# Transposing and copying out the row maxima two score pieces earlier in a differential attention kernel

### Which function is being tuned?

```python
A1 = jnp.einsum('bhqd,bhkd->bhqk', Q1, K1) * scaling
A2 = jnp.einsum('bhqd,bhkd->bhqk', Q2, K2) * scaling
A1 = jnp.where(causal, A1, neg_inf)
A2 = jnp.where(causal, A2, neg_inf)
attn = jax.nn.softmax(A1, -1) - lam * jax.nn.softmax(A2, -1)
O = jnp.einsum('bhqk,bhkd->bhqd', attn, V)
```

### What was edited?

PE's transposes of the maxima parts go from behind score piece 8 and its max tiles to behind score piece 6 and its max tile. ACT's copy of them goes from behind the exponential of piece 9 to behind that of piece 6. No instruction is added or removed.

```diff
                             if j in (3, 5, 7) and prev:
                                 values(prev, (j - 3) // 2)
-                            if j == 8 and rows_ahead:
+                            if j == 6 and rows_ahead:
                                 max_transpose(rows_ahead)
...
                             nc.scalar.activation(probs[:, p % 2, g, j % 2], psum[:, exp_bank(p, j), :], ACT.Exp,
                                                  scale=SCALE).then_inc(s_prob, 1)
+                            if j == 6 and pair_at(b, p, ROWS_AHEAD):
+                                rows_copy(pair_at(b, p, ROWS_AHEAD))
                             if j % 2 == 0:
                                 continue
-                            if g == 4 and pair_at(b, p, ROWS_AHEAD):
-                                rows_copy(pair_at(b, p, ROWS_AHEAD))
                             if g == 3 and pair_at(b, p, -1):
                                 pv_copy(pair_at(b, p, -1))
```

### What does the profiler show before the change?

How to read it: one execution, slowest core, us unless ns; L and a number is a source line. 1 busy time by engine, 2 the same in 40 slices (tenths; PEclk the granted TensorE clock), 3 DMA queues, 4 the chain that set the end, 5 groups by cost and what they waited for, 6 DMA issues and landing times. The chain is left out here.

```text
span 885.7 us, 24434 instructions
## 1 busy us (share of the span) xinstructions
PE 692.2 (78%) x7456; PEld 398.3 (45%) x7456; DVE 694.7 (78%) x1787; ACT 553.4 (62%) x1009; POOL 400.9 (45%) x975
## 2 busy tenths in 40 slices
PE   1867299999979989997998997999978655498910
PEld 1434164555544544553554554555532652365610
DVE  6674488889878977886886896889871589688997
ACT  1654127777757776775775775777776455367614
POOL 4454225555545554553554554556556422001143
PEclk9999558999989998998998998999998888699965
DMA  4899931221221121211221122121100000000003
GB/s 125 281 407 406 367 95 42 66 66 50 64 68 44 48 64 45 66 54 38 65 67 46 52 59 68 44 57 55 28 4 2 1 1 0 1 1 0 2 0 95
DMA packets 67658, 67.38 MB, mean 76 GB/s; under 512 B 10017, under 2 KB 58210, under 8 KB 67554
## 3 DMA queue, kind: packets, MB, share of 16 engines
q1 hardware_dynamic: 67554, 65.90, 23.2%
HBM read 33.23 MB, written 31.72 MB: 73 GB/s over the span
## 5 line engine op out<-in xcount | busy, mean ns | idle before, releaser
L907 DVE TENSOR_REDUCE nmax<-psum 128x1 f32<-128x512 f32 (+3 forms) x768 | 410.9, 594 | 76.0 <-PE psum L750 75.2
L878 ACT ACTIVATE probs<-psum 128x512 f32<-128x512 f32 x640 | 353.3, 593 | 152.6 <-PE psum L778 150.9
L683 POOL TENSOR_SCALAR_AFFINE_SELECT probs<-probs 128x256 f32<-128x256 f32 (+1 forms) x448 | 188.9, 442 | 224.8 <-ACT probs L878 224.8
L746 PE MATMUL psum<-k_st,q_st 48*128 48x512 bf16 (+3 forms) x1024 | 261.0, 317 | 20.4 <-DVE psum L957 17.0
L778 PE MATMUL psum<-q_st,k_st 51*128 51x128 bf16 (+3 forms) x1024 | 226.3, 310 | 22.6 <-issue 18.0
L748 PE MATMUL psum<-diag_r,diag_l 64*128 64x128 bf16 x1024 | 210.3, 226 | 0.0
L750 PE MATMUL psum<-diag_r,diag_l 64*128 64x64 bf16 x1024 | 188.0, 194 | 0.0
L796 PE MATMUL psum<-probs,v_aug 128*17 128x512 f32 (+3 forms) x2048 | 184.1, 455 | 0.3 <-POOL probs L683 0.3
L778 PEld LDWEIGHTS psum<-q_st,k_st 51*128 51x128 bf16 x1024 | 68.4, 95 | 144.4 <-ACT probs L878 103.2
L750 PEld LDWEIGHTS psum<-diag_r,diag_l 64*128 64x128 bf16 x1024 | 102.2, 100 | 37.6 <-issue 7.5
L748 PEld LDWEIGHTS psum<-diag_r,diag_l 64*128 64x128 bf16 x1024 | 96.9, 98 | 7.8 <-issue 1.4
(11 more groups left out here) (159 smaller groups left out, 870.6 us busy)
## 6 DMA issues: line engine op xcount, KB each, us to landing
q_st<-q_scratch SPq DMA_DIRECT2D x128, 96.0 KB, 2.3
k_st<-k_scratch SPq DMA_DIRECT2D x128, 96.0 KB, 2.4
q_scratch<-probs SPq DMA_DIRECT2D x16, 384.0 KB, 4.0
k_scratch<-probs SPq DMA_DIRECT2D x16, 384.0 KB, 4.1
v_scratch<-v_out SPq DMA_DIRECT2D x8, 544.0 KB, 5.7
v_aug<-v_scratch SPq DMA_DIRECT2D x64, 68.0 KB, 1.8
q_scratch<-probs SPq DMA_DIRECT2D x16, 256.0 KB, 4.1
k_scratch<-probs SPq DMA_DIRECT2D x16, 256.0 KB, 4.0
```

The source lines that it names most:

```text
L683: ins = nc.gpsimd.affine_select(out=v, in_=v, compare_op=ALU.is_ge, fill=0.0, base=0, pattern=[[0, v.shape[1]], [1, P]], channel_multiplie ...
L746: nc.tensor.matmul(bank[:, a * w:(a + 1) * w], q_st[r0:r0 + KR, s, qb * P:w], k_st[r0:r0 + KR, s, 0:w], start=True, stop=False)
L878: nc.scalar.activation(probs[:, p % 2, g, j % 2], psum[:, exp_bank(p, j), :], ACT.Exp, scale=SCALE).then_inc(s_prob, 1)
L907: nc.vector.tensor_reduce(nmax[:, p % 2, qb, combos[0]:combos[-1] + 1:2], bank[:, 0:len(combos) * w].rearrange("p (a n) -> p a n", n=w), A ...
```

### How fast was the old version?

| | before |
|---|---|
| median of 3 runs | 889.54 us |
| profiled execution, its time | 887.43 us |
| profiled execution, span | 885.7 us |
| PE busy | 692.2 us (78%) |
| DVE busy | 694.7 us (78%) |
| ACT busy | 553.4 us (62%) |
| POOL busy | 400.9 us (45%) |
| in 345 to 445 us: PE / DVE / ACT / POOL busy | 90.38 / 83.66 / 71.86 / 54.47 us |

### What was predicted before the run?

PE's program order was taken to bound the attention step. Of about 0.55 us of wait, 0.3 us a step was counted as won: 62 x 0.3 = 18 us, giving about 871 us, with 860 to 882 us for 8 cases in 10.

### Did it help?

Change in run time: +0.54%.

The changed kernel is slower: median 892.12 us (6 runs, 891.2 to 895.81) against 888.47 us (6 runs, 887.27 to 890.15) measured beside it; the ratio is 1.0054 with a 95% interval of 1.0033 to 1.0075. The profiled executions took 892.77 us (span 891.1) and 887.43 us (span 885.7).

The account below looks back on a forecast made before the run.

Parts of the forecast that it names:

- PE's program order holds the step: Inside the attention, PE's order of instructions sets a pair's step; its one long regular gap stands before the output transposes.
- 0.55 us a step before deductions: PE's output transposes waiting for ACT's copy: 27.3 + 7.0 = 34.3 us over some 62 steps, not all to be won.
- PE works almost without a gap: PE inside the attention: busy nearly throughout, its one long regular gap being the wait for ACT's copy, about 0.55 us.
- tile 6 as a place where a later DVE would hold PE: Max tiles have three banks, so a DVE up to 0.3 us later holds PE at tile 1 and tiles 5 and 6.
- DVE's gap of 0.61 us ahead of tile 7: DVE's only gaps in a step, 0.61 + 0.17 us, set against its starting five reductions up to 0.3 us later.
- The delay itself: Moved transposes push piece 7, the values behind it and max tile 9 back by 0.39 us on PE.
- ACT has room for the copy: ACT has gaps enough to take the copy ahead of piece 7, some 2.3 us earlier than before.
- The further 0.15 us that score piece 1 was to wait: The copy of the values' result and the last exponentials come later, so piece 1 waits about 0.15 us.
- The other side that the prediction named: Delay on max tiles 8, 9 and exponentials 7 to 9 outweighs the gain: 0.15 us a step net, 898 us; slower 0.06.

### Why was the prediction wrong?

The main cause of the measured outcome: the four transposes that moved to behind score piece 6 hold up max tiles 8 and 9, for which DVE stands waiting (a score piece is one of ten parts of a pair's scores that PE (TensorE) computes in a step; a max tile is one of twelve products of PE of which DVE (VectorE) reduces the row maxima), and DVE's chain of reductions sets the length of a step. From the start of tile 7 to that of tile 9 DVE took 1.63 us instead of 1.26, which is more than the 0.27 us that the end of its wait for the output transposes gave back; the usual step of a pair went from 8.12 or 8.13 us to 8.21 or 8.22. With the transposes left in their old place and only ACT's copy moved, to behind the exponential of piece 8, the kernel took 875.8 us instead of 887.5; with ACT's copy as in the change and the transposes behind piece 4, it took 882.1 us. With the transposes behind piece 6 and the copy left in its old place, the step was 8.21 or 8.22 us, as after the whole change.

- The prediction said that PE's program order holds the step, that its one long gap is the wait of the output transposes for ACT's copy of the transposed maxima, and that removing this gap is worth up to 0.55 us a step before deductions. This is the step that failed. The gap did vanish, but a gap of PE is worth only what the chain through DVE gets of it. With the copy alone moved, the step fell by 0.25 us: DVE had waited for the output transposes with 0.17 us printed, and without that wait its reciprocal (the first thing it does with the transposed output) came 0.25 to 0.27 us sooner; beyond that DVE's own five reductions were the last to end. PE, which now came sooner, stood instead ahead of PSUM banks for max tiles that DVE had to free: in the changed kernel tile 6 followed tile 5 after 0.60 us instead of 0.41. The 0.55 us itself was too much: it adds the waits of matmuls (27.3 us) and of weight loads (7.0 us), but the second stand in steps that the first already count, so the gap was 0.52 us.
- "PE works almost without a gap" was read off rows that hide a wait. With 0.20 us of DVE work left out of the kernel before, it fell from 887.5 to 878.7 us and the step from 8.13 to 7.93 us: DVE was on the cycle already. Tile 6 followed tile 5 on PE after 0.22 us there and after 0.41 us in the kernel before, with PE drawn as busy in between; in each of 54 regular steps it began 0.06 us after DVE's reduction of tile 3 had ended, before the change and after it. The prediction named tile 6 as a place where a later DVE would hold PE, but not that DVE held it there already. The Trainium skill (Perfetto Trace Analysis, "Identifying the Most-Contended Engine") says that for TensorE the matmul busy share is not a good measure of how close a kernel is to roofline, because pipelined instructions look smaller in the trace. The pair of traces agrees that the share is a poor measure, though here it is drawn too large: PE's busy time rose from 692.2 to 726.8 us with the same 7456 matmuls, while the kernel got slower.
- DVE's gap of 0.61 us ahead of tile 7 was counted, with the 0.17 us, as the room that a later DVE has. It is no room: it is 0.61 us in the kernel before, in the changed one, and with only the copy or only the transposes moved. DVE's reduction of tile 3 frees the bank of tile 6, and PE then needs tile 6, a part of the values and score piece 6 before tile 7 is there (378.07 to 380.02 us in the changed kernel's trace), longer than DVE needs for the tiles it has left. The gap is part of the cycle, and it moves with it. The same page of the Trainium skill ("Optimization Strategy") says that a gap that repeats on the engine that should be saturated can mean that SBUF or PSUM is short for the next tile; the trace agrees with it, in the 0.24 us that PE waits for a bank ahead of tile 6.
- The delay itself was foreseen: 0.39 us of transposes ahead of piece 7, tile 9 "up to 0.3 us later". It measured 0.37 us. It was set against a gain of 0.55 us and should have been set against 0.25 to 0.27.
- That ACT has room for the copy ahead of the exponential of piece 7 was right for the time of a step: with the copy there and the transposes elsewhere, tile 7 to 9 took 1.26 us again. The further 0.15 us that score piece 1 was to wait cost nothing that these runs show: the piece did come to stand right behind the exponential that frees its bank (0.08 us after its end, 0.35 us before the change), but DVE's five reductions across that place ran without a gap in both kernels.
- The other side that the prediction named, a delay of tiles 8 and 9 that is more than the wait that is gone, is what happened, with 0.09 us a step where it put 0.15; the part of it that goes by the exponentials is not what cost.

Tile 2 to tile 7 takes the same 3.28 to 3.30 us in all of these kernels but the one with the transposes behind piece 4, because in each it is made of the same three parts: DVE reduces tiles 2 and 3, tile 6 begins on PE 0.06 us later (0.07 us in the kernel before with the DVE work left out), and DVE begins tile 7 1.95 us after that. That more banks or less work between tiles 6 and 7 would shorten it is not shown; no run changed either.

### What carries over to other kernels?

Follow a wait around the whole loop before pricing it: what its removal is worth is the gap that closes on the engine that is last to arrive at the next meeting point, here DVE's 0.25 us and not PE's 0.52. When work moves on an engine that feeds another, look at the consumer's rows at the new place: here 0.33 us of transposes ahead of a tile for which the consumer stood idle delayed it by 0.37 us, and among tiles that it had queued by 0.11 us. And a change of two halves is best tried as halves: here the copy moved alone (to behind piece 8) gained 1.4%, and the other half took the whole of it back.

### What did the runs show that was not expected?

In the kernel before, 0.20 us of DVE work (a product behind the reciprocal) was worth 0.20 us of every step, although DVE showed gaps of 0.17 and 0.61 us in each and PE none at the place where it waited for DVE. Two waits that are each the only printed gap of their engine can lie on one cycle.

The losses and gains of the two halves were not additive: moved alone, the copy gave -0.25 us a step, the transposes +0.09, both together +0.09. DVE's reciprocal comes at the later of two times, the end of its own reductions and the end of PE's output transposes; once the reductions are late, an earlier copy gives nothing.
